# Loading the next image's first channels into free buffers, and reading half of y back during the mix

### What does this kernel compute?

```python
x = x + conv3x3_one_kernel(group_norm(x), l0_w, l0_b)      # the same 3x3 kernel for every channel; this is y
v = group_norm(y)                                          # 32 groups of 6 channels
x1 = einsum('nchw,oc->nohw', v, conv1_w)                   # 192 -> 48 channels, the "mix"
x_0, x_05, x_1 = x1[:, :16], x1[:, 16:32], x1[:, 32:48]
# x_05: fractional Fourier transform, work on magnitude and phase, transform back, abs
# x_1:  rfft2, work on magnitude and phase, irfft2;  x_0: 1x1 convolution
out = y + einsum('nchw,oc->nohw', concat([x_0o, ifrft, x_1o]), conv2_w)   # 48 -> 192 channels
```

### What was edited?

Channels 0 to 47 of an image are loaded into `early`, a part of `area` that the transforms have finished with when the last stage begins, and are centred, convolved and read there; y of these channels is still written into `image`, which now waits for the store of the image before. Statistics, average, variance and deviation of these channels are computed between units of the last stage, whose results use three pairs of PSUM banks in place of four, and the transposes ahead of it use banks 4 to 7. `out` is stored, and the other channels loaded, by thirds of the channels in place of quarters with two at the end. Because `early` overlaps the second half of `wide`, only steps 0 to 7 of `wide` are read back during the convolution; steps 8 to 11 are issued after the last piece of `narrow`, steps 12 to 15 after the fourth step of the mix, and PE waits for them at steps 8 and 12.

```diff
+        early = area[:, at_f:at_f + CQ * W].rearrange("p (c w) -> p c w", w=W)
...
+        def x_of(c0, c1):
+            return early[:, c0:c1, :] if c0 < CQ else image[:, c0:c1, :]
+
+        PART = CQ // LOADS
+        ALL_PARTS = [slice(c, c + PART) for c in range(0, C, PART)]
...
-        READY = (8, 16, 24, 24)
-
-        FINAL_BANK = (4, 6, 0, 2)
+        READY = (8, 16, 24)
+
+        FINAL_BANK = (0, 2, 6)
...
+            for i in range(LOADS):
+                sp.dma_start(opening[:, i:i + 1], l0_b).then_inc(stored[0][i], 16)
...
                 for i, c in enumerate(parts_of(q)):
-                    sp.dma_start(image[:, c, :], x_v[0, :, c, :]).then_inc(loaded[q][i], 16)
+                    sp.dma_start(x_of(c.start, c.stop), x_v[0, :, c, :]).then_inc(loaded[q][i], 16)
...
                         for side in range(2):
-                            for i in range(0, STEPS, 8):
-                                sp.dma_start(wide[c0:c1, i:i + 8, side, :], src[:, side, i:i + 8, :]).then_inc(S["wide_in"], 16)
+                            sp.dma_start(wide[c0:c1, 0:KEPT, side, :], src[:, side, 0:KEPT, :]).then_inc(S["wide_in"], 16)
...
+                def wide_late(k, name):
+                    steps = slice(KEPT + 4 * k, KEPT + 4 * k + 4)
+                    src = y_px[0:128].rearrange("c (s i x) -> c s i x", s=2, x=PX)
+                    for side in range(2):
+                        sp.dma_start(wide[:, steps, side, :], src[:, side, steps, :]).then_inc(S[name], 16)
...
+                wide_late(0, "wide_3")
                 for a in range(0, STEPS - 2, 2):
                     out_steps(a, a + 2)
                     if a == 2:
                         narrow_late(0, "narrow_3")
+                        wide_late(1, "wide_4")
                     if a == 6:
                         narrow_late(1, "narrow_4")
...
-                for q0, qs in ((0, (0,)), (1, (1,)), (2, (2, 3))):
-                    sp.wait_ge(S["final_out"], n * NF + READY[q0])
-                    for q in qs:
-                        for i, c in enumerate(parts_of(q)):
-                            sp.dma_start(out_v[n, :, c, :], image[:, c, :]).then_inc(stored[q][i], 16)
-                    for q in qs:
-                        for i, c in enumerate(parts_of(q)):
-                            sp.wait_ge(stored[q][i], n * 16 + 16)
-                            sp.dma_start(image[:, c, :], x_v[n + 1, :, c, :]).then_inc(loaded[q][i], 16)
+                sp.wait_ge(S["back_copied"], n * PAIRS + PAIRS)
+                for i, c in enumerate(parts_of(0)):
+                    sp.dma_start(x_of(c.start, c.stop), x_v[n + 1, :, c, :]).then_inc(loaded[0][i], 16)
+                for third in range(3):
+                    sp.wait_ge(S["final_out"], n * NF + READY[third])
+                    done = [k for k, c in enumerate(ALL_PARTS) if third * C // 3 < c.stop <= (third + 1) * C // 3]
+                    for k in done:
+                        c = ALL_PARTS[k]
+                        sp.dma_start(out_v[n, :, c, :], image[:, c, :]).then_inc(stored[k // LOADS][k % LOADS], 16)
+                    for k in done:
+                        if k >= LOADS:
+                            c = ALL_PARTS[k]
+                            sp.wait_ge(stored[k // LOADS][k % LOADS], n * 16 + 16)
+                            sp.dma_start(image[:, c, :], x_v[n + 1, :, c, :]).then_inc(loaded[k // LOADS][k % LOADS], 16)
...
-                if g >= 3:
-                    pe.wait_ge(S["y_out"], n * G + g - 2)
+                if g >= 2:
+                    pe.wait_ge(S["y_out"], n * G + max(g - 2, 1))
                 for j in range(2):
-                    c = slice(g * CG + 3 * j, g * CG + 3 * j + 3)
+                    x = x_of(g * CG + 3 * j, g * CG + 3 * j + 3)
                     o = ps[:, CONV_BANK[g % 3] + j, 0:3 * W].rearrange("p (c w) -> p c w", c=3)
-                    mm(o, band[:, 1, :], image[:, c, :], start=True, stop=False)
-                    mm(o[:, :, 1:W], band[:, 0, :], image[:, c, 0:W - 1], start=False, stop=False)
-                    last = mm(o[:, :, 0:W - 1], band[:, 2, :], image[:, c, 1:W], start=False, stop=True)
...
-            with pe.Fori(0, N) as n:
-
-                x_average(n, 0)
-                x_variance(n, 0)
+            x_average(0, 0)
+            x_variance(0, 0)
+
+            def one_image(n, more):
...
                     if i == KEPT:
+                        pe.wait_ge(S["wide_3"], n * 32 + 32)
                         pe.wait_ge(S["narrow_3"], n * 32 + 32)
                     if i == KEPT + 4:
+                        pe.wait_ge(S["wide_4"], n * 32 + 32)
                         pe.wait_ge(S["narrow_4"], n * 32 + 32)
...
-                pe.wait_ge(S["wide_in"], n * 128 + 128)
+                pe.wait_ge(S["wide_in"], n * 64 + 64)
...
-                        last = turn(ps[0:T, t % 4, i * 128:(i + 1) * 128], sides[:, :, j], ident)
+                        last = turn(ps[0:T, 4 + t % 4, i * 128:(i + 1) * 128], sides[:, :, j], ident)
...
-                    if u < 4:
+                    if u < 3:
                         for name in ("t_turned_act", "t_turned_dve"):
-                            pe.wait_ge(S[name], n * 8 + (u + 1 if u < 2 else u + 5))
-                    if u >= 4:
-                        pe.wait_ge(S["final_out"], n * NF + u - 3)
+                            pe.wait_ge(S[name], n * 8 + (1, 2, 8)[u])
+                    if u >= 3:
+                        pe.wait_ge(S["final_out"], n * NF + u - 2)
                     for bank in range(2):
-                        o = ps[:, FINAL_BANK[u % 4] + bank, 0:w * m].rearrange("p (c s w) -> p c s w", s=2, w=w // 2)
+                        o = ps[:, FINAL_BANK[u % 3] + bank, 0:w * m].rearrange("p (c s w) -> p c s w", s=2, w=w // 2)
...
+                    if more and u == NF - 3:
+                        x_average(n + 1, 0)
+                    if more and u == NF - 1:
+                        x_variance(n + 1, 0)
+
+            with pe.Fori(0, N - 1) as n:
+                one_image(n, True)
+            one_image(N - 1, False)
...
                 def centre(g):
-                    nc.scalar.activation(image[:, group(g), :], image[:, group(g), :], ACT.Identity,
+                    x = x_of(g * CG, (g + 1) * CG)
+                    nc.scalar.activation(x, x, ACT.Identity,
                                          bias=nmean0[:, g:g + 1]).then_inc(S["centred"], 1)
...
-                    nc.scalar.copy(work_r[0:T, t // 4, 512 * (t % 4):512 * (t % 4) + 512], ps[0:T, t % 4, :])\
+                    nc.scalar.copy(work_r[0:T, t // 4, 512 * (t % 4):512 * (t % 4) + 512], ps[0:T, 4 + t % 4, :])\
...
-                if g % (GQ // LOADS) == 0:
+            def x_stats(n, q, g, js=(0, 1)):
+                if g % (GQ // LOADS) == 0 and 0 in js:
                     dve.wait_ge(loaded[q][g // (GQ // LOADS)], n * 16 + 16)
-                for j in range(2):
+                for j in js:
                     c = (q * GQ + g) * CG + 3 * j
-                    linked[2] = v.bn_stats(parts[:, g, 6 * j:6 * j + 6], image[:, c:c + 3, :])
+                    linked[2] = v.bn_stats(parts[:, g, 6 * j:6 * j + 6], x_of(c, c + 3))
 
...
             x_aggregate(0)
+            x_dev(0, 0)
+            x_rstd(0, 0)
...
+                        if q == 0 and i % (GQ // LOADS) == 0:
+                            dve.wait_ge(stored[0][i // (GQ // LOADS)], n * 16 + 16)
                         o = ps[:, CONV_BANK[g % 3]:CONV_BANK[g % 3] + 2, 0:3 * W]
                         y = image[:, group(g), :].rearrange("p (a c) w -> p a (c w)", a=2)
-                        v.scalar_tensor_tensor(y, o, rstd0[:, g:g + 1], y, ALU.mult, ALU.add).then_inc(S["y_out"], 1)
+                        xc = x_of(g * CG, (g + 1) * CG).rearrange("p (a c) w -> p a (c w)", a=2)
+                        v.scalar_tensor_tensor(y, o, rstd0[:, g:g + 1], xc, ALU.mult, ALU.add).then_inc(S["y_out"], 1)
...
-                    o = ps[:, FINAL_BANK[u % 4]:FINAL_BANK[u % 4] + 2, 0:w * m].rearrange("p b (c w) -> p b c w", w=w // 2)
+                    o = ps[:, FINAL_BANK[u % 3]:FINAL_BANK[u % 3] + 2, 0:w * m].rearrange("p b (c w) -> p b c w", w=w // 2)
                     v.tensor_tensor(y, y, o, ALU.add).then_inc(S["final_out"], 1)
-                    if more and NF - GQ - 2 <= u < NF - 2:
-                        x_stats(n + 1, 0, u - (NF - GQ - 2))
+                    first = NF - 4 - 2 * GQ
+                    if more and first <= u < NF - 4:
+                        x_stats(n + 1, 0, (u - first) // 2, ((u - first) % 2,))
+                    if more and u == NF - 4:
+                        x_aggregate(0)
                     if more and u == NF - 2:
-                        x_aggregate(0)
+                        x_dev(n + 1, 0)
+                if more:
+                    x_rstd(n + 1, 0)
```

(56 more changed lines are left out.)

### What does the profiler show before the change?

How to read it: one execution, slowest core, us unless ns; L and a number is a source line. 1 busy time by engine, 2 the same in 40 slices (tenths; PEclk the granted TensorE clock), 3 DMA queues, 4 the chain that set the end, 5 groups by cost and what they waited for, 6 DMA issues and landing times.

```text
span 6274.1 us, 79745 instructions
## 1 busy us (share of the span) xinstructions
PE 5450.4 (87%) x27096; PEld 3967.6 (63%) x27096; DVE 3551.0 (57%) x6691; ACT 1850.6 (29%) x2864; POOL 782.0 (12%) x613
## 2 busy tenths in 40 slices
PE   7798897988979889798888988889888897898977
PEld 4484865748657485574856748567485674846747
DVE  6554574546745457464574645646456474564744
ACT  1321413224132241422314223142232423314132
POOL 0200302003020020200202002030020301103011
PEclk9899998999989999899998999999999998999989
DMA  8358093580926709267192762917629185291852
GB/s 200 92 145 213 11 276 83 155 208 16 276 71 168 194 27 275 62 180 183 44 266 54 197 166 56 253 54 205 158 67 245 51 213 150 79 243 41 230 133 81
DMA packets 1381339, 913.41 MB, mean 146 GB/s; under 512 B 30928, under 2 KB 1276192, under 8 KB 1374624
## 3 DMA queue, kind: packets, MB, share of 16 engines
q1 hardware_dynamic: 1380896, 907.70, 56.2%
HBM read 454.59 MB, written 452.98 MB: 145 GB/s over the span
## 4 chain that ended last, share of the span: by engine, by line
issue 87%; POOL 10%; PE 2%; POOLq 0%; DVE 0%; ACT 0%; DVEq 0%; ACTq 0%
POOL area L841 2%; POOL area L837 2%; POOL area L845 2%; POOL area L855 2%; POOL area L849 1%; POOL area L887 1%; PE ps L692 1%; PE ps L632 0%; PE ps L633 0%; PE ps L648 0%; PE ps L649 0%; PE ps L579 0%; PE ps L680 0%; PE ps L598 0%; POOLq L840 0%
## 5 line engine op out<-in xcount | busy, mean ns | idle before, releaser
L471 PE MATMUL ps<-image,band 128*128 128x384 f32 x2048 | 851.9, 498 | 6.0 <-ACT image L701 6.0
L472 PE MATMUL ps<-image,band 128*128 128x381 f32 x2048 | 833.3, 489 | 0.0
L473 PE MATMUL ps<-image,band 128*128 128x381 f32 x2048 | 832.2, 488 | 0.0
L1021 DVE SCALAR_TENSOR_TENSOR image<-ps,rstd,image 128x768 f32<-128x768 f32 x512 | 516.9, 1010 | 463.6 <-PE ps L473 463.6
L692 PE MATMUL ps<-blk_o,area 98*128 98x128 f32 x6144 | 708.5, 276 | 3.9 <-DVE image L1202 3.6
L692 PEld LDWEIGHTS ps<-blk_o,area 98*128 98x128 f32 x6144 | 693.0, 192 | 18.0 <-DVE image L1202 18.0
L837 POOL TENSOR_TENSOR area<-area 128x512 f32<-128x512 f32 (+1 forms) x96 | 128.2, 1335 | 4600.1 <-ACT area L745 4600.1
L701 ACT ACTIVATE image<-image,nmean 128x768 f32<-128x768 f32 x512 | 431.3, 922 | 870.3 <-DVE dev L1000 744.1
L1068 DVE COPY area<-ps 128x512 f32<-128x512 f32 x128 | 125.5, 1018 | 985.9 <-PE ps L548 985.9
L472 PEld LDWEIGHTS ps<-image,band 128*128 128x128 f32 x2048 | 394.1, 192 | 277.6 <-issue 11.6
L473 PEld LDWEIGHTS ps<-image,band 128*128 128x128 f32 x2048 | 393.8, 192 | 271.8 <-issue 9.8
(11 more groups left out here) (173 smaller groups left out, 7569.2 us busy)
## 6 DMA issues: line engine op xcount, KB each, us to landing
image<-x SPq DMA_DIRECT2D x256, 768.0 KB, 9.2
y_px<-image SPq DMA_DIRECT2D x512, 384.0 KB, 5.3
out<-image SPq DMA_DIRECT2D x256, 768.0 KB, 7.7
area<-y_px SPq DMA_DIRECT2D x128, 1024.0 KB, 15.2
x_px<-area SPq DMA_DIRECT2D x224, 192.0 KB, 2.7
area<-y_px SPq DMA_DIRECT2D x64, 512.0 KB, 6.8
area<-x_px SPq DMA_DIRECT2D x256, 128.0 KB, 2.5
area<-y_px SPq DMA_DIRECT2D x32, 480.0 KB
```

The source lines that it names most:

```text
L471: mm(o, band[:, 1, :], image[:, c, :], start=True, stop=False)
L472: mm(o[:, :, 1:W], band[:, 0, :], image[:, c, 0:W - 1], start=False, stop=False)
L473: last = mm(o[:, :, 0:W - 1], band[:, 2, :], image[:, c, 1:W], start=False, stop=True)
L1021: v.scalar_tensor_tensor(y, o, rstd0[:, g:g + 1], y, ALU.mult, ALU.add).then_inc(S["y_out"], 1)
```

### How fast was the old version?

| quantity | before |
|---|---|
| median of 3 runs | 6274.4 us (6264.01 to 6284.65) |
| profiled execution: time, span | 6275.94 us, 6274.1 us |
| PE busy | 5450.4 us (87%) |
| DVE busy | 3551.0 us (57%) |
| ACT busy | 1850.6 us (29%) |
| DMA, mean over the span | 146 GB/s |
| HBM read, written | 454.59 MB, 452.98 MB |

### What did the forecast say?

TensorE was taken to set the end nearly everywhere. From 6274 us, 143 for the steps between images, 72 for the mix and its wait, and 5 for the last store gave about 6054 us, 8 in 10 between 5990 and 6140.

### What happened to the run time?

The kernel now needs 0.94% less time.

| quantity | before | changed |
|---|---|---|
| median | 6269.77 us (6264.01 to 6284.65, 4 runs) | 6215.65 us (6213.71 to 6218.05, 4 runs) |
| ratio | | 0.9906, 95% interval 0.9894 to 0.9918 |
| profiled execution: time, span | 6275.94 us, 6274.1 us | 6215.07 us, 6213.3 us |
| PE busy | 5450.4 us | 5450.0 us |

The change makes the kernel 54 us faster, a quarter of the 220 us that the sum had promised.

A forecast was written before the change was run, and what follows sets the result against it.

The forecast's parts named there:

- the steps from one image to the next: Between images: statistics chain moved between the last units, faster last units and a faster convolution start; 9.5 us, 15 times, 143 us.
- the mix and the wait ahead of it: Wait for y before the mix shortened, less new waits inside the mix; net 4.5 us, 16 times, 72 us.
- a shorter end: At the end of the kernel: a shorter last store saves some 5 us once.
- faster last units: Last units of an image lose their double statistics; put at 1 us a step.
- The clock: First six convolution records of an image, at half clock before, should run near full clock; 1.5 us a step.
- The front of the mix: Wait for y ahead of the mix, 9.5 us: no queue backlog after less traffic, so 8 us go.
- The new waits in the mix: Steps 8 and 12 of the mix: 4.2 MB more traffic there adds 3.5 us of waits.
- The feared case: Late reads queue up, slower `narrow`: some 25 us per mix, clock falls, end near 6400 us; slower given 0.04.

### Why was the prediction wrong?

The direction was right, faster, and the size was not: 54 us came of the 220 that were promised, 143 for the steps from one image to the next, 72 for the mix and the wait ahead of it, and 5 for a shorter end. The first two terms failed.

**The step to the next image: the gap that the change uncovered.** The prediction said that 9.3 us of idle TensorE between the last unit and the next convolution would shrink to about 2.5, with the clock kept, and together with faster last units bring 9.5 us in each of 15 steps. The statistics did move between the units as foreseen, and the last units gave 0.92 us (1 expected). But the step shrank only from 9.09 to 5.71 us in the mean, and the convolution after it got 0.35 us slower in place of 1.5 faster. What took the statistics' place is TensorE's jump back to the head of its loop. It stands exactly there in the program, between one image's last unit and the next one's first convolution. Before, it passed while TensorE waited for the statistics anyway (4.73 us, with the jump and without it); with that wait gone it was exposed.

This is the main cause of the outcome, shown in three ways. In the changed kernel's own trace 14 steps have gaps of 5.1 to 7.2 us and the fifteenth, which runs into straight code, has 0.58. When TensorE's loop was turned so that the jump stood ahead of the mix, all 15 steps took about 1.1 us and the way from the convolution to the mix grew by 2.99 us. That kernel took 6203.02 us: a second jump, VectorE's, then delayed the convolution (127.97 us in the mean). And with TensorE's and VectorE's loops written out the changed kernel took 6114.05 us in place of 6215.65, with 4.60 us gone from the step and 2.14 us from the convolution in the mean. The kernel before, written out in the same way, took 6266.02 us. So the change is worth 152 us without jumps and 54 us with them.

A fetch of code fits this. In the changed kernel's gap the only packet on an instruction queue between 3119 and 3125 us is one in the window from 3122 to 3123, about 2 us before TensorE starts at 3124.80 (queue, packets, MB, share of 16 engines):

```profile
q8 instruction: 1, 0.02, 6.0%
```

Each of the 14 steps with a jump has one such packet, begun 2.5 us before TensorE starts; the step without a jump has none. The data queue holds 87.8% of the engines' time in that same window. The Trainium skill, page "Runtime: NRT & Kernel Launch", section "Instruction fetch mechanics", states that code comes in blocks of 16 KiB, read ahead in sequence, and that a taken branch to a page not at hand waits for a DMA fetch of it. The trace agrees in the size (252 packets on this queue carry 4.13 MB, 16.4 KB each) and in the moment. That the gap is a fetch is so far argued and not tested, and so is that it lasts 5 us because the fetch stands among data packets.

**The clock.** The prediction gave the convolution's first records 1.5 us a step, expecting them near full clock. With the jump's 5.35 us ahead of them they ran at half clock (granted clock 0.50, 1.64 us for a pair of records that takes 0.81 at full clock); without jumps they ran at 1.00, and the convolution fell from 126.84 us before to 125.05, which is 1.8 us. The term was right for a kernel without the jump.

**The front of the mix: 8 us expected, 3 measured.** The prediction took the 9.5 us wait for y as a backlog of the queue that 7 MB less traffic would clear. The backlog was only the lateness of the issue. Before, the last read-back was issued at 3286.43 and TensorE began the mix at 3295.13, 8.7 us later; after, it was issued at 3257.37 and TensorE began at 3266.60, 9.2 us later. Against the end of the convolution (3277.26 and 3252.27) the issue came 4.1 us earlier; the time from issue to start did not get shorter. It was not traffic that filled it: in the kernel before the DMA engines stood half idle in these 8.7 us, and this is all that the queue moved (3286.43 to 3295.13; the last row has packets, MB, share of 16 engines):

```profile
DMA packets 99, 0.93 MB, mean 107 GB/s; under 512 B 42, under 2 KB 42, under 8 KB 42
...
q1 hardware_dynamic: 99, 0.93, 50.5%
```

In the changed kernel the late reads stand right behind. With the first 2.1 MB of them issued two steps later, 4.5 us of the 6.19 us wait were still there, so 1.7 us was sharing with these reads. With them, in four microseconds of that stretch (3258 to 3262) 0.72 MB moved, 180 GB/s, although the queue moved 300 GB/s in a stretch of the convolution (3131 to 3150 us):

```profile
DMA packets 147, 0.72 MB, mean 180 GB/s; under 512 B 27, under 2 KB 27, under 8 KB 114
```

Why the last pieces, of 30 and 6 channels, land slowly stays open; no other shape was tried.

**The new waits in the mix** were sized at 3.5 us and measured 3.10. With the 3.04 us won at the front that makes the late half of y worth nothing, and a kernel with this part of the change alone indeed took 6283.8 us against 6277.2, with the same 14.2 us from the convolution to the mix: the 3.1 MB of the early load added nothing there. The feared case, 25 us of late reads in each mix, did not come.

In the sum: of the 143 us for the steps 59 came (15 times 3.38 + 0.92 - 0.35 us), of the 72 us for the mix and its front nothing (3.04 won, 3.10 lost), and the 5 us of the shorter end came (5.6). The transforms, which the change leaves alone, took 0.38 us an image more. Without the two jumps the steps bring 160 us, 10.68 us each (the step from 9.09 to 1.11 us, the last units from 51.95 to 51.04, the convolution from 126.84 to 125.05), so the first term fell short by the jumps alone. The second fell short because the time from issue to start stayed as it was.

### What carries over to other kernels?

Before a wait is taken away, look at what else passes in its shadow: a loop's jump back shows in no row while its engine waits, and shows as idle time with "issue" or with an implausible releaser once the wait is gone. Where a loop ends in straight code, its last turn has no jump, and a trace shows what the jump costs: compare the gap there with the others (0.58 us here against 5.1 to 7.2). In the kernel before only VectorE's loop ended so, and its last step took 7.41 us where the others took 8.91 to 9.59; TensorE's jump could not be read from it. And a wait that ends with a DMA has two parts, how late the transfer is issued and how long it takes from issue to landing. They have to be read separately: here the change brought the issue forward by 4.1 us, and the 8.7 us behind it became 9.2.

### What did the runs show that was not expected?

A jump back is priced by the place where it stands: TensorE's made gaps of 5.1 to 7.2 us at the step, and when it was moved ahead of the mix it made a wait of 9.13 us out of one of 6.19; VectorE's showed as some 1.8 us behind the statistics before, and as up to 6.82 us at the step when TensorE's was gone. Turning TensorE's loop in the kernel before made VectorE's waits on "issue" grow from 24.1 to 49.9 us and the kernel slower by 41 us, although the moved jump cost nothing in its new place (16.66 against 17.21 us). A second jump hidden behind the first is why moving one gained 13 us and writing both out gained 102.
